# A language-model block on one core: pre stage three steps earlier, first rows gathered in the pass before, passes written out, C and y double-buffered, head values on 128 partitions

## The edit

- `pre_step(t)` is 1 + 3t, so pre of a pass runs at steps 1 to 25 (the gate's last part at 27) instead of 4 to 30; `post_step` and `chunk_step` stay. The flag is computed at steps 26 to 28.
- A pair of tiles is gathered at pre_step(2p) - 7, which for the first pair is step 26 of the pass before; overlay at +2, SP's store at +4, statistics and inverse deviation at +5 (for the first pair step 31 of the pass before). `due` says to which sequence a step belongs. A pass -2 is put ahead for the first gather.
- The hardware loop goes: passes 3 to 6 are written out, waits have constants, and the semaphore increments that stood between waits in the loop (`plain`) go. The branch on the flag stays.
- C is written straight into one of two buffers (`cs`), y into one of two (`y`); the copies `c_now`, `y_now`, `id_now`, `row_now` go. POOL's first part of post may start at step 4 (before: 5).
- Head values: `db_raw` and `db_parts` are 128 partitions x 512 tokens instead of 64 x 1024: tokens 0 to 511 on partitions 0 to 63, the others on 64 to 127. The two halves of z use different rows of the array. The third transpose of proj becomes a matmul with the identity whose output lies in column group 0 or 64. DVE subtracts the low parts in two instructions of 32 x 512.

The diff, cut: left out are declarations of semaphores, the removed `plain` calls, renamed tiles in the setup, and context.

```diff
@@ -48,17 +48,22 @@
...
-    return 4 + 3 * t
+    return 1 + 3 * t
...
-    return max(6 * p - 2, 0)
+    return pre_step(2 * p) - 7
+def due(b, h, step):
+    c = b + 1 + (h - step) // H
+    return c if (h - step) % H == 0 and 0 <= c < B else None
...
-FLAG_STEP = 29
+FLAG_STEP = 26
...
@@ -91,8 +96,8 @@
...
         diag32 = sb("diag32", [P, BLK])
-        next_head = sb("next_head", [2 * H, H])
-        head_sel = sb("head_sel", [2 * H, H], F32R)
+        next_head = sb("next_head", [P, H])
+        head_sel = sb("head_sel", [P, H], F32R)
...
@@ -108,16 +113,16 @@
...
         row_i = sb("row_i", [P, B * TILES], I32)
-        id_now, row_now = sb("id_now", [P, TILES], I32), sb("row_now", [P, TILES], I32)
+        train_id = sb("train_id", [P, 1], I32)
...
-        br_raw, c_raw, db_raw = sb("b_raw", [N, L]), sb("c_raw", [N, L]), sb("db_raw", [2 * H, L])
-        cc, db_parts = sb("c_now", [N, L]), sb("db_parts", [2 * H, L], F32R)
+        br_raw, cs, db_raw = sb("b_raw", [N, L]), sb("c_now", [N, 2, L]), sb("db_raw", [P, DM])
+        db_parts = sb("db_parts", [P, DM], F32R)
...
         picked = sb("picked", [P, DM])
-        y_next, y_now = sb("y_next", [P, TILES, H]), sb("y_now", [P, TILES, H])
+        y = sb("y", [P, 2, TILES, H])
...
@@ -231,25 +225,26 @@
...
+            one(-2)
...
             one(2, pre=True, ssm=True, before=True, post=True, ffn=True)
-            with eng.Fori(3, B - 1) as b:
+            for b in range(3, B - 1):
...
         def rows(b, t):
-            return bass.ds(b * L + t * P, P)
+            return slice(b * L + t * P, b * L + t * P + P)
...
             sp.dma_start(row_i[:, 0:TRAIN], train_row.partition_broadcast(P)).then_inc(s_ids, 16)
-            sp.dma_start(id_now[0:TRAIN, 0:1], train_col).then_inc(s_ids, 16)
+            sp.dma_start(train_id[0:TRAIN, :], train_col).then_inc(s_ids, 16)
...
@@ -298,12 +293,13 @@
...
                                 weights(b - 2, c)
+                    for p in range(TILES // 2):
+                        c = due(b, h, gather_step(p) + 4)
+                        if c is not None:
+                            wait(sp, s_g2[p % 2], 32 * (2 * c + p // 2 + 1))
+                            for t in (2 * p, 2 * p + 1):
+                                sp.dma_start(h0_dram[rows(c, t), :], emb[:, t % 4, :]).then_inc(s_hs[p % 2], 16)
                     if pre:
-                        for p in range(TILES // 2):
-                            if h == gather_step(p) + 2:
-                                wait(sp, s_g2[p % 2], 32 * (2 * (b + 1) + p // 2 + 1))
-                                for t in (2 * p, 2 * p + 1):
-                                    sp.dma_start(h0_dram[rows(b + 1, t), :], emb[:, t % 4, :]).then_inc(s_hs[p % 2], 16)
...
@@ -373,30 +362,19 @@
...
                 wait(pool, s_xn, TILES * b + 2 * p - 2)
...
                     pool.indirect_dma_start(emb[:, t % 4, :], None, W,
-                                            bass.IndirectOffsetOnAxis(id_now[:, t:t + 1], 0)).then_inc(s_g1[p % 2], 16)
+                                            bass.IndirectOffsetOnAxis(id_i[:, TILES * b + t:TILES * b + t + 1], 0)).then_inc(s_g1[p % 2], 16)
...
                 wait(pool, s_g1[p % 2], 32 * (2 * b + p // 2 + 1))
...
                     pool.indirect_dma_start(emb[:, t % 4, :], None, adapted_dram,
-                                            bass.IndirectOffsetOnAxis(row_now[:, t:t + 1], 0),
+                                            bass.IndirectOffsetOnAxis(row_i[:, TILES * b + t:TILES * b + t + 1], 0),
...
             def one(b, pre=False, ssm=False, before=False, post=False, ffn=False):
-                if pre:
-                    wait(pool, s_g2[1], 32 * 2 * (b + 1))
-                    wait(pool, s_g2[0], 32 * 2 * (b + 1))
-                    col = bass.ds((b + 1) * TILES, TILES)
-                    pool.tensor_copy(id_now[:, :], id_i[:, col]).then_inc(s_idn, 1)
-                    pool.tensor_copy(row_now[:, :], row_i[:, col]).then_inc(s_idn, 1)
-                    pool.wait_ge(s_idn, 2 * (b + 1) + 2)
...
@@ -406,32 +384,29 @@
...
                                            ALU.mult).then_inc(s_xp, 1)
+                    for p in range(TILES // 2):
+                        c = due(b, h, gather_step(p))
+                        if c is not None:
+                            gather(c, p)
+                        c = due(b, h, gather_step(p) + 2)
+                        if c is not None:
+                            overlay(c, p)
                     if pre:
-                        for p in range(TILES // 2):
-                            if h == gather_step(p):
-                                gather(b + 1, p)
-                            if h == gather_step(p) + 1:
-                                overlay(b + 1, p)
...
                                 pool.tensor_tensor(xn[:, t % 2, :], xn[:, t % 2, :], dp_row[:, :], ALU.mult).then_inc(s_xd, 1)
-                    if post and h == 5:
-                        wait(pool, s_yr, 2 * GROUPS * b)
-                        wait(pool, s_ym, TILES * (b - 1))
-                        pool.tensor_copy(y_now[:, :, :], y_next[:, :, :]).then_inc(s_yn, 1)
...
                             half = 4 * (b - 1) + t // 2
-                            if h == max(post_step(t) - 2, 5):
+                            if h == post_step(t) - 2:
                                 wait(pool, s_qx, 16 * (n + 1))
-                                wait(pool, s_yn, b)
+                                wait(pool, s_yr, 2 * GROUPS * b - 1 + t // 4)
                                 g = q_xd[:, 0, :].rearrange("p (h d) -> p h d", d=HD)
-                                pool.tensor_tensor(g, g, y_now[:, t, :].unsqueeze(2).broadcast_to([P, H, HD]),
+                                pool.tensor_tensor(g, g, y[:, (b - 1) % 2, t, :].unsqueeze(2).broadcast_to([P, H, HD]),
...
@@ -537,9 +509,6 @@
...
                             decay(b, h - 1)
-                        if h == 5:
-                            wait(act, s_y, 2 * GROUPS * b)
-                            act.activation(cc[:, :], c_raw[:, :], ACT.Copy).then_inc(s_cc, 1)
...
@@ -566,10 +535,12 @@
...
                                     wait(act, s_dbl, b + 1)
-                                    wait(act, s_cc, b + 1)
+                                    wait(act, s_y, 2 * GROUPS * b)
                                 act.activation(br_raw[:, cols], ps_p[:, 0:P], ACT.Copy)
-                                act.activation(c_raw[:, cols], ps_p[:, P:2 * P], ACT.Copy)
-                                act.activation(db_raw[:, cols], ps_p[0:2 * H, 2 * P:3 * P], ACT.Copy).then_inc(s_pe, 1)
+                                act.activation(cs[:, (b + 1) % 2, cols], ps_p[:, P:2 * P], ACT.Copy)
+                                low, at = 2 * H * (t // 4), P * (t % 4)
+                                act.activation(db_raw[low:low + 2 * H, at:at + P], ps_p[low:low + 2 * H, 2 * P:3 * P],
+                                               ACT.Copy).then_inc(s_pe, 1)
...
@@ -583,15 +554,16 @@
...
                                 last.then_inc(s_hc, 1)
+                    for p in range(TILES // 2):
+                        c = due(b, h, gather_step(p) + 5)
+                        if c is not None:
+                            n = 4 * c + p
+                            q = 2 * (p % 2)
+                            wait(act, s_mv, 2 * n + 2)
+                            act.activation(rstd[:, q:q + 2], mv[:, q:q + 2, 1], ACT.Ln, bias=eps_c).then_inc(s_ln, 1)
+                            wait(act, s_ln, n + 1)
+                            act.activation(rstd[:, q:q + 2], rstd[:, q:q + 2], ACT.Exp, scale=-0.5).then_inc(s_rs, 1)
                     if pre:
-                        for p in range(TILES // 2):
-                            if h == gather_step(p) + (4 if p else 3):
-                                n = 4 * (b + 1) + p
-                                q = 2 * (p % 2)
-                                wait(act, s_mv, 2 * n + 2)
-                                act.activation(rstd[:, q:q + 2], mv[:, q:q + 2, 1], ACT.Ln, bias=eps_c).then_inc(s_ln, 1)
-                                wait(act, s_ln, n + 1)
-                                act.activation(rstd[:, q:q + 2], rstd[:, q:q + 2], ACT.Exp, scale=-0.5).then_inc(s_rs, 1)
...
@@ -656,8 +628,9 @@
...
                     for half in range(2):
-                        pe.matmul(ps_z[:, half, :], head_sel[:, h:h + 1].broadcast_to([2 * H, P]),
-                                  db_parts[:, DM * half:DM * half + DM], start=False, stop=True,
+                        low = 2 * H * half
+                        pe.matmul(ps_z[:, half, :], head_sel[low:low + 2 * H, h:h + 1].broadcast_to([2 * H, P]),
+                                  db_parts[low:low + 2 * H, :], start=False, stop=True, tile_position=(low, 0),
...
@@ -665,12 +638,10 @@
...
                     wait(pe, s_pick, n)
-                    if g == 0:
```

(52 more changed lines are left out.)

49 lines of the change are left out of this document (12 added, 37 removed).

## The program it belongs to

```python
W_adapted = W.at[token_indices].add(delta_rows)
h = W_adapted[x]                                # embedding of 8 x 1024 ids
xn = layernorm(h)
B_ssm, C_ssm, delta_bias = split(xn @ Wx)       # 128, 128 and 32 columns
gate = sigmoid(xn @ Wg + bg)
delta = softplus(delta_bias[..., :, None] + B_ssm[..., None, :])   # 32 heads x 128
hs = exp(delta * A) * hs_before + delta * delta                    # along the 1024 tokens
y = einsum('blhn,bln->blh', hs, C_ssm)
h = h + ((y[..., None] + xg * Dp) * gate) @ Wo
x2 = layernorm(h)
# router: the 128 tokens with the largest x2 @ Wr + br go through W1, gelu, W2,
# are weighted by a softmax, and are added to h + x2
```

## Where the time went without the edit

| | us |
|---|---|
| runs (median of 3) | 1864.13 (1863.75 to 1867.52) |
| the profiled execution | 1864.22 |
| its span, first to last instruction | 1862.5 |
| busy PE / DVE / ACT / POOL | 1384.3 / 1441.0 / 1357.5 / 617.8 |
| chain that ended last | PE 48%, ACT 17%, issue 17%, DVE 14% |

### Its profile

How to read it: one execution, slowest core, us unless ns; L and a number is a source line. 1 busy time by engine, 2 the same in 40 slices (tenths; PEclk the granted TensorE clock), 3 DMA queues, 4 the chain that set the end, 5 groups by cost and what they waited for, 6 DMA issues and landing times.

```text
span 1862.5 us, 27950 instructions
## 1 busy us (share of the span) xinstructions
PE 1384.3 (74%) x9218; PEld 956.4 (51%) x9218; DVE 1441.0 (77%) x1950; ACT 1357.5 (73%) x1993; POOL 617.8 (33%) x451
## 2 busy tenths in 40 slices
PE   1858768884799759994899759984999658837645
PEld 0635536662676437662676347652775336416332
DVE  6347679998797888888997898888797879983340
ACT  0479999996698759986798859985798759921101
POOL 3423125533443334424444334424353023212300
PEclk9978858985799859995899769995899659958858
DMA  3322123423255424543265425443265215425624
GB/s 115 125 74 78 41 77 108 136 85 103 70 187 166 129 80 137 176 153 113 78 205 153 129 92 158 148 149 115 80 204 157 93 34 165 162 77 159 201 63 131
DMA packets 140699, 228.31 MB, mean 123 GB/s; under 512 B 18241, under 2 KB 51521, under 8 KB 140517
## 3 DMA queue, kind: packets, MB, share of 16 engines
q1 hardware_dynamic: 128436, 205.02, 33.9%
q0 software_dynamic: 12080, 21.15, 4.6%
HBM read 156.74 MB, written 86.11 MB: 130 GB/s over the span
## 4 chain that ended last, share of the span: by engine, by line
PE 48%; ACT 17%; issue 17%; DVE 14%; DMA 2%; POOL 1%; ACTq 0%; DVEq 0%; SPq 0%; POOLq 0%
PE ps_t L641 8%; PE ps_b L641 8%; PE ps_z L659 6%; PE ps_p L641 5%; PE ps_f L782 5%; PE ps_f L775 4%; ACT u L526 4%; PE ps_y L672 4%; ACT decay L482 4%; ACT u L535 4%; DVE states L937 3%; DVE one_hot L895 2%; PE ps_b L710 2%; DVE one_hot L892 2%; PE ps_x L691 1%
## 5 line engine op out<-in xcount | busy, mean ns | idle before, releaser
L937 DVE TENSOR_TENSOR_SCAN states<-decay,states 128x1024 f32<-128x1024 f32 x256 | 623.8, 2437 | 53.6 <-ACT decay L482 52.8
L659 PE MATMUL ps_z<-db_parts,head_sel 64*128 64x512 f32 x512 | 217.2, 509 | 152.7 <-ACT u L526 134.9
L526 ACT ACTIVATE u<-ps_z 128x1024 f32<-128x1024 f32 x256 | 261.5, 1021 | 94.0 <-PE ps_z L659 71.9
L482 ACT ACTIVATE decay<-u,a_t 128x1024 f32<-128x1024 f32 x256 | 293.3, 1146 | 0.0
L476 ACT ACTIVATE states<-u 128x1024 f32<-128x1024 f32 x256 | 270.3, 1056 | 0.0
L535 ACT ACTIVATE u<-u 128x1024 f32<-128x1024 f32 x256 | 270.1, 1055 | 0.3
L434 POOL TENSOR_TENSOR q_xd<-q_xd,y_now 128x512 f32<-128x512 f32 x64 | 88.2, 1377 | 427.6 <-DMA q_xd<-skip 426.1
L659 PEld LDWEIGHTS ps_z<-db_parts,head_sel 64*128 64x128 f32 x512 | 88.3, 215 | 250.7 <-ACT u L526 176.9
L672 PE MATMUL ps_y<-states,c_now 128*32 128x128 f32 x4096 | 166.4, 313 | 39.3 <-DVE picked L963 35.8
L419 POOL TENSOR_TENSOR xn<-xn,dp_row 128x512 f32<-128x512 f32 x64 | 100.8, 1575 | 247.5 <-PE ps_x L691 247.3
L672 PEld LDWEIGHTS ps_y<-states,c_now 128*32 128x32 f32 x4096 | 123.7, 124 | 94.1 <-issue 55.8
(11 more groups left out here) (168 smaller groups left out, 2898.6 us busy)
## 6 DMA issues: line engine op xcount, KB each, us to landing
ffn_w<-W SPq DMA_DIRECT2D x128, 512.0 KB, 4.2
embedded<-emb SPq DMA_DIRECT2D x64, 256.0 KB, 2.4
skip<-xn SPq DMA_DIRECT2D x64, 256.0 KB, 3.2
gates<-gate SPq DMA_DIRECT2D x64, 256.0 KB, 4.2
q_xd<-skip SPq DMA_DIRECT2D x64, 256.0 KB, 3.9
q_gate<-gates SPq DMA_DIRECT2D x64, 256.0 KB, 4.3
q_h<-embedded SPq DMA_DIRECT2D x64, 256.0 KB, 2.8
normed<-x SPq DMA_DIRECT2D x64, 256.0 KB, 4.2
```

The costliest lines, as they stand in the source:

```text
L482: act.activation(a[:, h % ASLOTS, :], u[:, h % USLOTS, :], ACT.Exp, scale=a_t[:, h:h + 1]).then_inc(s_a, 1)
L526: act.activation(now, z, ACT.Exp).then_inc(s_zr, 1)
L659: pe.matmul(ps_z[:, half, :], head_sel[:, h:h + 1].broadcast_to([2 * H, P]), db_parts[:, DM * half:DM * half + DM], start=False, stop=True ...
L937: dve.tensor_tensor_scan(s, a[:, h % ASLOTS, :], s, 0.0, ALU.mult, ALU.add).then_inc(s_scan, 1)
```

## Forecast, written ahead of the run

The bound moves within a full pass: DVE's ordered list, PE, ACT, then PE. Five full passes -42.5, boundaries +2, prologue -1.6, passes 0, 1, 7 and end -1, -1, -1.5, -0.5: together -46 from 1864.1, 1818 us, range 1786 to 1846.

## Measured

Change in run time: -2.9%.

| | before | after |
|---|---|---|
| median of 4 runs each, us | 1863.94 (1862.85 to 1867.52) | 1808.98 (1805.75 to 1816.09) |
| ratio | | 0.9707, 95% interval 0.9675 to 0.9739 |
| profiled execution / its span | 1864.22 / 1862.5 | 1816.09 / 1814.3 |
| exp(0) of pass 2 to exp(0) of pass 7 | 1037.9 | 996.3 |

The changed kernel is faster by 2.9%. The execution that was profiled is the slowest of its four; its span is 48.2 us shorter than the one before, where 46 were forecast. In what follows exp is L498, z L632, the scan L911, the split products L613 of the changed kernel.

What follows compares the result with a forecast made beforehand.

Steps and rivals of the forecast that it cites:

- Steps 25 to 30: Heads 25 to 30 of a full pass, PE-bound: moving pre earlier gives -5.5 us, ACT taking over near 28.
- Steps 0 to 5: Heads 0 to 5 of a full pass, bound by DVE's ranking: -1.5 us, including -2.1 for first-row statistics leaving.
- Steps 6 to 8: Heads 6 to 8 of a full pass, PE-bound: four overlapping pairs of head-value matmuls give -1.1 us.
- rival 3: More won: heads 25 to 30 another -3 us a pass, PE faster at heads 6 to 8, -2; 1793, chance 0.14.
- the full pass: Each of five full passes: -1.5 - 1.1 - 1.1 - 5.5 + 0.7 = -8.5 us, to about 196.
- The z pair: Two PE matmuls feeding each head's exp: halves overlap, 0.66 to 0.43 us, counting where PE bounds or exp waits.
- Rival 1: The two halves of each head's matmul pair on PE don't overlap: +17 us, 1835, chance 0.14.
- The third product: Each tile's third transpose on PE becomes an fp32 matmul: +0.25 us a tile, +0.7 a pass.
- Leaving the loop: Three pass boundaries leave the hardware loop, ACT standing longer after the flag's branch: 3 x 1.3 = +4 us.
- Boundary: Pass ends: earlier flag saves 1.86 us, ACT's rstd waits 1.7 for new statistics; these cancel, except -2 at 6 to 7.
- rival 2: DVE takes over steps 25 to 31 of full passes, gaining 2 rather than 5.5 us: +17.5, 1835, chance 0.15.
- Rival 4: Slower: DVE stops for ACT at steps 2 and 5, up to 5.4 us each: +65, 1883, chance 0.07.

Runs made afterwards that it cites:

- rstd later: Changed kernel with ACT's inverse deviation of row pairs 1 to 3 one step later (6, 12, 18 instead of 5, 11, 17): 1812.08 us, 0.9724 of the kernel before.
- the subtraction first: Changed kernel with DVE's subtraction of head values ahead of the scan of head 30 instead of behind it: 1806.18 us, 0.9688 of the kernel before.

## Afterwards

### Why the prediction came out as it did

The forecast of 1818 stands against 1809.0 and, for the profiled execution, against 1816.1. By its own steps:

- **Steps 25 to 30**, -5.5 with ACT taking over near 28 us: -5.8 in pass 4, 27.7 to 27.8 in all five. Right, and worked from the right row, the pass that had none of that work.
- **Steps 0 to 5**, -1.5, failed: +4.2. The step "at step 3 it loses the statistics and the round trip" looked at the first pair of rows only. The second pair's statistics moved up as well, stand behind the ranking, and ACT waits 10.9 us for them. It cost nothing, as the experiment "rstd later" shows, since the same time comes off steps 6 to 8.
- **Steps 6 to 8**, -1.1, failed in size: -9.6 in pass 2, -1.9 in pass 4, -5.9 in the mean of five. The second half of rival 3 happened where the kernel before had been at its slowest: passes 2, 3 and 6 took 206.9 to 211.4 us against the 204.7 of pass 4, most of the difference in this stretch. How much of that is the change, and how much the execution, one profile each doesn't show.
- Hence **the full pass**: about 196 was foretold, 199.3 is the mean, from a mean of 207.6 before. The five took 41.6 us less, where 42.5 less 2 for the boundaries were forecast. In the mean a pass has +3.9 in steps 0 to 5, -5.9 in 6 to 8, -0.3 in 9 to 20, -1.1 in 21 to 24, -5.7 in 25 to 30 and +0.8 in step 31. The total is right because two misses cancel: steps 0 to 8 together gave 2.0 where 2.6 were forecast, by another division than was forecast. That the passes started from a longer time than pass 4 was luck. A forecast from one pass needed the other four beside it.
- **Steps 9 to 19** unchanged at 72: 71.7. The stretch runs from exp(9) to exp(21) in the earlier trace rows too, so it is steps 9 to 20. Right against the kernel before. With the steps moved and the old pairs they were 73.2 in four passes of five, but the changed kernel run again has that in two.
- **The z pair** 0.66 to 0.43: measured so. **Its worth**, with the third product -0.9 - 1.1 - 1.1 + 0.7 = -2.4 a pass, is a term that was mis-sized: with pass 7 it makes some 14 us, and the medians give 21 alone on the kernel before and 30 on the moved steps. In the profiled executions it is -11.3 / 5 = -2.3 a pass alone, as said, and (1021.1 - 989.7) / 5 = -6.3 on the moved steps, the surplus mainly in steps 6 to 8. Rival 1 would then have given 1844 rather than 1835.
- **The third product**, +0.25 a tile: 0.42 to 0.67. Right. The rule on changing the tiling mode, weighed there, belonged in the z pair too: of the 1.41 us from the first transpose to the second product on 64 rows, 0.39 go when the pair is widened to 128, and the row of the pair carried about 0.10 of it unseen.
- **Leaving the loop**, +4, failed: -4, from -9 to 0. The Trainium skill (Runtime: NRT & Kernel Launch, Instruction fetch mechanics) prefers unrolled code, and by it I would have written 1814; the median leans its way, with no change at the edge of the interval. In the changed kernel the stand isn't what the boundary waits for.
- **Boundary**: "these cancel" failed. The branch's cost left the critical path, and DVE's order took its place: 11.0 to 12.7 in pass 4. This is rival 2 in one step instead of seven.
- **Pass 7, pass 1, pass 0, prologue**: -1.5, -1, -1 and -1.6 forecast; -2.0 (175.7 to 173.6 from its exp(0) to the first copy of the logits in pass 8), -3.1, -0.8 and -0.5 measured.
- **Rival 4** fell: its stop is 3.73 us in pass 4, once in steps 0 to 5, and hidden.

### What to carry to other kernels

Read each stretch in every pass, and in more than one execution, before pricing a change from one of them. And don't take for granted that two edits add: here both gave 48.2 us of passes 2 to 6 (1037.9 to 989.7), and each alone 11.3 and 16.8 (1037.9 to 1026.6 and to 1021.1); the medians, 50 against 21 and 20, lean the same way without settling it. Before splitting data over row tiles for overlap, try zeros on the idle rows: it needs one wider operand, keeps the other layouts, and gave the same time. A wait that moves may be neither gain nor loss; follow what ends the stretch.

### What the hardware showed that was not expected

A pair of matmuls on 64 rows between matmuls on 128 costs 0.17 us on the way in (three transposes ahead of it 0.42 against 0.25) and about 0.20 on the way out (0.66 against 0.54 to 0.56 for the pair, 0.33 against 0.23 for its successor, 0.25 against 0.15 for a 320-column one). Two matmuls on separate row tiles take together what one on 64 rows alone does, 0.43 at the higher clock (the gate's bias matmul in the earlier trace rows), and 0.80 with their end at the lower. And the idle time of an engine after a taken branch is no constant: 4.91 us with "issue" as its end in one unrolled version, but 1.52 us, ended by its input, in another with the same branch. Part of it is when ACT's sequencer can read the flag. In the version that only unrolls, to pass 5, and in the one with the subtraction first, to pass 5:

```profile
L224 ACTq TENSOR_LOAD <-careful_i x1: 616/616/616, 1047.9 to 1047.9; - x1
...
L218 ACTq TENSOR_LOAD <-careful_i x1: 278/278/278, 1015.1 to 1015.1; - x1
```

The first read comes right behind the flag, which is made at steps 29 to 31 there, and 1.3 us before ACT's last instruction of the pass ends; the second comes 2.2 us before. But from the read to exp(0) it is 6.2 us in the one and 3.7 in the other, so most of the difference lies behind the read, and what it rests on is open.
